# Reading the receptance of column units in place: one strided read on VectorE for one copy on ScalarE

## The chip, the cores and the metric

The kernel runs as one program on the 8 cores of one Trainium2 chip; each core takes 2 of the 16 images. The metric is the device time of the slowest core in microseconds. Engine names in the profile: PE is TensorE, PEld its weight loads, DVE VectorE, ACT ScalarE, POOL GpSimd, SP the engine that issues most DMAs.

## The reference, cut to what matters

The input x has 16 images of 192 channels and 56 x 56 places, all f32. A first block (pointwise and 13 x 13 depthwise convolution with batch norms, exact GELU) is followed by a vision-RWKV block: attention, then feed-forward. The change lies in attention:

```
xi  = omni(layernorm(tok))                 # 5x5 depthwise mixture
k, v, sr = xi @ wk.T, xi @ wv.T, sigmoid(xi @ wr.T)
v   = wkv(decay[0]/T, first[0]/T, k, v)                    # scan over places row by row
v2  = wkv(decay[1]/T, first[1]/T, k by column, v by column)  # scan over places column by column
tok = tok + gamma1 * ((sr * v2 back in row order) @ wo.T)
```

`wkv` is a recurrence over the T = 3136 places of an image, for each channel: a running maximum o, and two decayed sums p (of factor times v) and q (of factor), with output (A p + B v) / (A q + B). The second scan divides by its denominator and is multiplied by sigmoid(r) = 1 / (1 + exp(-r)). The kernel joins the two: it multiplies the denominator by (1 + exp(-r)), and divides once.

## The kernel before, in words

The stages follow each other with a barrier between them: `prepare`, `depthwise`, `omni` for attention, `attention`, `omni` for feed-forward, `feed_forward`. All of them keep their planes in HBM, and a stage loads what the one before stored.

In `attention` a core has two images of 192 channels. They are laid out as three tiles of 128 channels: the first 128 of one image, the two remainders of 64 together, and the first 128 of the other. There are four steps (`TILES + 1`). In step s PE and ACT make k, v and exp(-r) of tile s (`k_all`, `v_all`, `r_all`, each 3136 values for a channel, in row order), in 7 chunks of 448. The scans of a tile are cut into 7 row units and 7 column units of 448 places (`QT`); a column unit holds 8 columns of 56 places. In a step the 7 row units of tile s are mixed with the 7 column units of tile s-1 by a fixed list (`ROWS_AT`): three column units come first, then the two kinds are mixed. The last step has column units alone, and with them the projection out, the residual addition and the squares of image 0; image 1 comes behind.

Each engine walks over the same list of units, with its own order of operations written out by hand, and semaphores between the engines:

- ACT: the place of the running maximum that is carried on (L1400), the copy of k in column order for column units (L1409), evacuations of PE's projections between them (L1383, mixT_low and mixT_ends at L1373), the exponentials of the input factor (L1388) and the decay factor (L1394), the logarithm (L1421) of the denominator, then for the unit behind it the copy of r in column order (L1416, if that is a column unit), then the exponential of minus the logarithm (L1426), which is the reciprocal. Squares of tok (L1432) stand behind it.
- POOL: the exponents (L1498, L1504), the product of factor and v (L1514, which reads v in place, in column order for column units), the division by a product with the reciprocal (L1523), which is written to `r_all` in place in column units.
- DVE: three scans of a unit, two of them the sums (L1567) and one the running maximum of the unit two places on (L1557), the numerator (L1583), and the denominator: one operation in row units (L1593), and two in column units, the denominator itself (L1601, to PSUM, over the used decay factor) and its product with 1 + exp(-r) (L1604). L1604 reads ACT's copy `receptance_by_column` and writes to `input_factor`, where ACT's logarithm takes it up.

`part_of` gives a unit's piece of a tile in row order: for a column unit 8 runs of 56 elements, each 224 bytes from the one before. `grid` gives a contiguous piece of 448 the same two dimensions. The copy of r waits for the evacuation of the last chunk of r of its tile, and, as there is one buffer, for the product of the unit before (`d_done`).

Of the kernel before, what the change touches and what calls it, by code (L numbers as in the profile page):

```python
# [16 lines left out]
ALU = mybir.AluOpType  # L17
ACT = mybir.ActivationFunctionType
# [16 lines left out]
NCH = PJ // JC  # L35
TC = JC * PXC
NQ = NCH
# [4 lines left out]
QT = HW // NQ  # L42
# [1049 lines left out]
def attention(nc, B, keep, mix, y, sy, tok, sums_dst):  # L1092
# [13 lines left out]
    with ExitStack() as ctx:  # L1106
        m = Mem(nc, ctx)
# [11 lines left out]
        rS = m.sb("r_all", [128, RS, HW])  # L1119
# [10 lines left out]
        bank_read = m.sem("projection_evacuated")  # L1130
# [7 lines left out]

        O = [m.sb(f"run_max{u}", [128, 1 + QT]) for u in range(RING)]
        AX = m.sb("decay_exponent", [128, QT])  # L1140
        R = m.sb("receptance_by_column", [128, QT])
        A = [m.ps(f"decay_factor{u}") for u in range(2)]
        E = [m.sb(f"input_factor{u}", [128, QT]) for u in range(RING)]
        EV = [m.sb(f"input_times_v{u}", [128, QT]) for u in range(EVS)]
# [5 lines left out]
        decay_kept = m.sem("decay_in_psum")  # L1150
        run_started = m.sem("run_max_started")
        carry_done = m.sem("run_max_carried")
        receptance_ready = m.sem("receptance_by_column_ready")
        o_done = m.sem("run_max_done")
        a_arg = m.sem("decay_exponent_done")
        e_arg = m.sem("input_exponent_done")
# [6 lines left out]
        d_done = m.sem("denominator_done")  # L1163
# [5 lines left out]
        def need(eng, sem, value):  # L1169

            if value > 0:
                eng.wait_ge(sem, value)
# [50 lines left out]
        entry = {}  # L1223
# [15 lines left out]
        def finished(step):  # L1239

            pair, kind = divmod(step - 3, 3)
            return 2 * pair + kind if step >= 3 and kind < 2 else None
# [7 lines left out]
        def part_of(t, unit):  # L1250

            slot = unit.tile % t.shape[1]
            if unit.rows:
                return t[:, slot, unit.q * QT:(unit.q + 1) * QT].rearrange("p (a b) -> p a b", b=W)
            by_column = t[:, slot, :].rearrange("p (r w) -> p w r", r=W)
            return by_column[:, unit.q * QW:(unit.q + 1) * QW, :]

        def grid(t):
            return t[:, 0:QT].rearrange("p (a b) -> p a b", b=W)
# [105 lines left out]
        def _(act):  # L1365
            def mix(step, t, half):
                if t >= NCH or half >= turns(step):
                    return
                e = entry["turn", step, t, half]
                pair, kind = divmod(step, 3)  # L1370
                to = (x_low[:, low_slot(2 * pair + kind, t), :], x_end[:, t, :])[half]
                act.wait_ge(bank_ready, e + 1)
                act.activation(to, turned(bank(e), 128), ACT.Copy).then_inc(bank_read, 1)  # L1373
# [12 lines left out]
            def input_factor(unit):  # L1386
                act.wait_ge(e_arg, unit.count())
                act.activation(E[unit.slot][:, :], E[unit.slot][:, :], ACT.Exp).then_inc(e_exp, 1)  # L1388
# [19 lines left out]
                need(act, wkv_done, unit.count(RING))  # L1408
                act.activation(grid(E[unit.slot]), part_of(kS, unit), ACT.Copy).then_inc(kt_done, 1)  # L1409

            def receptance(unit):

                if unit is not None and not unit.rows:
                    act.wait_ge(bank_read, entry["project", unit.tile, NCH - 1, 2] + 1)
                    need(act, d_done, unit.count(1))
                    act.activation(grid(R), part_of(rS, unit), ACT.Copy).then_inc(receptance_ready, 1)  # L1416

            def log(unit):
                e = E[unit.slot][:, :]
                act.wait_ge(d_done, unit.count())  # L1420
                act.activation(e, e, ACT.Ln).then_inc(ln_done, 1)  # L1421
# [15 lines left out]
            for step in range(TILES + 1):  # L1437
                done = finished(step)
                rows = step < TILES
                if rows:  # L1440
                    for half in range(2):
                        mix(step, 0, half)
                if step == 0:
                    for half in range(2):
                        mix(step, 1, half)
                    for t in range(2):
                        for o in range(3):
                            evacuate(step, t, o)
                        for half in range(2):
                            mix(step, t + 2, half)  # L1450
                    carry(line[1])
                    input_factor(line[0])
                    decay_factor(line[0])
                for unit in steps[step]:
                    after, second = near(unit, 1), near(unit, 2)
                    carry(second)
                    column_k(second)
                    t = second.q if second is not None and second.rows and second.step == step else None
                    if t is not None:
                        evacuate(step, t, 0)  # L1460
                    if after is not None:
                        input_factor(after)
                    if t is not None:
                        evacuate(step, t, 1)
                    if after is not None:
                        decay_factor(after)
                    if t is not None:
                        evacuate(step, t, 2)
                    log(unit)
                    receptance(after)  # L1470
                    if t is not None:
                        mix(step, t + 2, 0)
                    invert(unit)
                    if t is not None:
                        mix(step, t + 2, 1)
                    if rows and step and unit.position == 0:
                        for half in range(2):
                            mix(step, 1, half)
                    if done is not None:
                        group = group_at(step, unit.position - 1)  # L1480
                        if group is not None:
                            squares(done, group)
                if done is not None:
                    if step == TILES:
                        squares(done, NCH - 2)
                    squares(done, NCH - 1)
# [52 lines left out]
        def _(dve):  # L1539
# [49 lines left out]
            def outputs(unit):  # L1589
                e = E[unit.slot]  # L1590
                dve.wait_ge(q_done, unit.count())
                if unit.rows:
                    dve.scalar_tensor_tensor(e[:, :], e[:, :], unit.bonus, Q, ALU.mult, ALU.add).then_inc(d_done, 1)  # L1593
                    numerator(unit)
                    keep_last(unit)
                    return

                numerator(unit)
                keep_last(unit)
                whole = A[unit.slot % 2][:, 0:QT]  # L1600
                dve.scalar_tensor_tensor(whole, e[:, :], unit.bonus, Q, ALU.mult, ALU.add).then_inc(bonus_done, 1)  # L1601
                dve.wait_ge(bonus_done, unit.tile * NQ + unit.q + 1)
                dve.wait_ge(receptance_ready, unit.tile * NQ + unit.q + 1)
                dve.scalar_tensor_tensor(e[:, :], R[:, :], 1.0, whole, ALU.add, ALU.mult).then_inc(d_done, 1)  # L1604

            def add_residual(image, group):
                if group == 0:
# [492 lines left out]
```

## Time and profile before

| what | us |
|---|---|
| median of 3 runs (lowest, highest) | 946.34 (942.34, 947.53) |
| the profiled execution | 943.2 |
| its span, slowest core (core 5), clock 0.859 | 941.3 |
| spans of the 8 cores | 929.4 to 941.3 |
| DVE busy in the span | 565.3 (60%) |
| ACT busy in the span | 514.5 (55%) |
| PE busy in the span | 665.3 (71%) |
| POOL busy in the span | 327.9 (35%) |

The span runs from the first to the last instruction of the slowest core, and the run's own time has 1.9 us around it. Busy shares are means over stages with different limits, so they say little of one stage. A row that ends in "idle before" tells how long the engine stood still ahead of this instruction and which instruction's signal ended that. Attention lies between about 322 and 597 us. In a view in order of time, ends of instructions overlap the next start, since engines are pipelined.

### The profile page before, as it was taken

To read this page: it belongs to the slowest core of one execution; us is meant where nothing else is said; L and a number is where in the kernel's file an instruction comes from. 1 tells how busy PE (TensorE), PEld (TensorE's weight loads), DVE (VectorE), ACT (ScalarE), POOL (GpSimd) and SP (SyncE) were. 2 spreads that over 40 slices of the span, in tenths; PEclk is the share of its full clock that TensorE was granted. 3 is DMA by queue.
4 is the path that set the end of the run, shared out by engine and by line. 5 is a ranking of instruction groups with operands and counts; after the bars stand their busy time and mean duration, and the time that the engine had idled before them with its cause. 6 is when DMAs were issued, how large, how long until landed. Compare 5 with 4: busy or idle time off the path is not lost. (4 is left out here: it accounts for less than half of the span.)

```text
span 941.3 us, 14229 instructions; the slowest of 8 cores (929.4 to 941.3 us)
## 1 busy us (share of the span) xinstructions
PE 665.3 (71%) x5310; PEld 523.8 (56%) x5310; DVE 565.3 (60%) x754; ACT 514.5 (55%) x1089; POOL 327.9 (35%) x306
## 2 busy tenths in 40 slices
PE   2982799971981595882772682187708999999997
PEld 2981688851871352221332582066707888888886
DVE  4513255565990078999999971299803555555554
ACT  1662356541641277797787884353504565656563
POOL 5401000000000067798888610630212353535252
PEclk9985799995996697897895886588957999999999
DMA  8875745233456914032000026576479900000000
GB/s 174 259 187 142 241 145 176 101 129 112 133 151 143 180 18 76 1 74 45 0 0 0 1 47 151 176 194 217 126 156 180 191 17 31 15 30 16 30 15 30
DMA packets 62508, 96.76 MB, mean 103 GB/s; under 512 B 9632, under 2 KB 45713, under 8 KB 62385
## 3 DMA queue, kind: packets, MB, share of 16 engines
q1 hardware_dynamic: 58810, 91.92, 37.8%
q0 software_dynamic: 1248, 3.65, 1.6%
q10 hardware_dynamic: 2381, 0.28, 0.4%
q8 instruction: 42, 0.69, 0.3%
q14 instruction: 27, 0.22, 0.1%
HBM read 60.61 MB, written 35.22 MB: 102 GB/s over the span
## 5 line engine op out<-in xcount | busy, mean ns | idle before, releaser
L1883 POOL TENSOR_TENSOR hidden_part<-hidden_whole,hidden_part 128x448 fp32r<-128x448 f32 x84 | 93.9, 1153 | 153.0 <-ACT hidden_part L1862 153.0
L256 PE MATMUL omni_ps<-conv_windows,conv_bands 114*56 114x112 f32 x1536 | 82.2, 266 | 30.8 <-DVE conv_windows L1019 29.5
L256 PEld LDWEIGHTS omni_ps<-conv_windows,conv_bands 114*56 114x56 f32 x1536 | 77.0, 133 | 38.7 <-issue 32.4
L1772 PE MATMUL f_out_ps<-hidden_part,ffn_wv_parts 128*128 128x448 f32 (+1 forms) x420 | 92.3, 375 | 0.7 <-POOL hidden_part L1883 0.7
L1772 PEld LDWEIGHTS f_out_ps<-hidden_part,ffn_wv_parts 128*128 128x128 f32 (+1 forms) x420 | 73.3, 180 | 14.7 <-POOL hidden_part L1883 5.4
L256 PE MATMUL dw_ps<-conv_windows,conv_bands 116*56 116x112 f32 (+1 forms) x1536 | 79.2, 261 | 0.0
L256 PEld LDWEIGHTS dw_ps<-conv_windows,conv_bands 116*56 116x56 f32 x1536 | 73.9, 131 | 9.0 <-ACT conv_out L833 7.3
L1918 DVE TENSOR_SCALAR hidden_whole<-f_hid_ps 128x448 f32<-128x448 f32 x84 | 52.2, 622 | 32.6 <-POOL hidden_part L1883 20.6
L1074 ACT ACTIVATE conv_out<-omni_ps 120x224 f32<-120x224 f32 x96 | 29.2, 377 | 65.3 <-PE omni_ps L256 39.5
L1322 PE MATMUL proj_ps<-mixT_ends,kvr_weights_ends 128*128 128x448 f32 x126 | 64.1, 592 | 0.0
L765 DVE COPY conv_bands<-dw_band_ps 128x512 f32<-128x512 f32 x42 | 27.4, 687 | 60.6 <-PE dw_band_ps L226 60.6
L1320 PE MATMUL proj_ps<-mixT_low,kvr_weights_low 128*128 128x448 f32 x84 | 43.1, 598 | 28.0 <-ACT k_all L1383 27.0
L1498 POOL TENSOR_TENSOR input_factor<-k_all,run_max 128x448 f32<-128x448 f32 x21 | 20.6, 979 | 117.5 <-DVE run_max L1557 117.4
L971 POOL MEMSET omni_zero<- 128x1 f32 x2 | 0.2, 98 | 174.2 <-POOLq L639 129.0
L1514 POOL TENSOR_TENSOR input_times_v<-input_factor,v_all 128x448 f32<-128x448 f32 x42 | 52.4, 1249 | 18.3 <-ACT input_factor L1388 18.0
L1015 DVE TENSOR_TENSOR conv_windows<-conv_windows,omni_scale 108x1024 f32<-108x1024 f32 x48 | 56.5, 1216 | 1.7 <-DMA conv_windows<-inside 1.7
L1019 DVE TENSOR_TENSOR conv_windows<-conv_windows,omni_shift 108x1024 f32<-108x1024 f32 x48 | 56.4, 1216 | 0.0
L1336 PE MATMUL out_ps<-attention_out_weights,r_all 128*112 128x193 f32 x112 | 32.7, 378 | 32.2 <-POOL r_all L1523 18.2
L477 PE MATMUL pw_ps<-pointwise_weights,conv_bands 97*112 97x192 f32 x224 | 39.8, 341 | 18.5 <-DMA conv_bands<-x 18.5
L1772 PE MATMUL f_hid_ps<-ffn_mixT_part,ffn_wk_high 128*128 128x448 f32 x168 | 50.8, 383 | 0.0
L833 ACT ACTIVATE conv_out<-dw_ps,dw_bias 120x112 f32<-120x112 f32 x96 | 26.2, 358 | 43.9 <-PE dw_ps L256 43.9
L1862 ACT ACTIVATE hidden_part<-hidden_whole 128x448 fp32r<-128x448 f32 x84 | 48.7, 580 | 2.7
(206 smaller groups left out, 1613.7 us busy)
## 6 DMA issues: line engine op xcount, KB each, us to landing
conv_windows<-x_pointwise SPq DMA_DIRECT2D x48, 208.0 KB
conv_windows<-y_gelu SPq DMA_DIRECT2D x28, 288.0 KB
conv_windows<-tok SPq DMA_DIRECT2D x24, 288.0 KB
x_pointwise<-conv_windows SPq DMA_DIRECT2D x8, 672.0 KB
y_gelu<-conv_out SPq DMA_DIRECT2D x48, 112.0 KB
att_mix<-conv_out SPq DMA_DIRECT2D x48, 112.0 KB
ffn_mix<-conv_out SPq DMA_DIRECT2D x48, 112.0 KB
ffn_mix<-ffn_mix SPq DMA_DIRECT2D x8, 672.0 KB
```

What stands on the lines that cost most here:

```text
L256: mm = pe.matmul(bank[half * HALF:half * HALF + TP, :, :, lo:hi], bands[0:ROWS[k], at:at + TP], windows[0:ROWS[k], :, half * SETS + q // S ...
L477: mm = pe.matmul(ps[n % NB][0:PXC, q * C:(q + 1) * C], xin[b][0:rows, at:at + PXC], wpw[0:rows, k, :], start=(k == 0), stop=(k == KT - 1))
L1015: dve.tensor_mul(v, v, table(scale, b)).then_inc(scaled, 1)
L1019: dve.tensor_sub(v, v, table(shift, b)).then_inc(centred, 1)
L1320: pe.matmul(to[:, 0:TC], keep.w_low[:, o, 0:LOW], low[kind // 2], start=True, stop=False)
L1322: pe.matmul(to[:, 0:TC], keep.w_end[:, o, part * 128:(part + 1) * 128], x_end[:, t, :], start=False, stop=True).then_inc(bank_ready, 1)
L1336: pe.matmul(to, att[0][:, PXC * j:PXC * (j + 1)], keep.wo[:, 0, :], start=True, stop=False)
L1514: pool.tensor_tensor(grid(EV[unit.n % EVS]), grid(E[unit.slot]), part_of(vS, unit), ALU.mult).then_inc(ev_done, 1)
L1772: return pe.matmul(bank, rounded(w), rounded(x), start=start, stop=stop)
L1862: act.activation(rounded(kk[n % 2][0][:, h, :]), whole[h % KW], ACT.Copy).then_inc(kh_ready, 1)
L1883: pool.tensor_tensor(rounded(kk[n % 2][1][:, h, :]), whole[h % KW], kk[n % 2][0][:, h, :], ALU.subtract).then_inc(kl_ready, 1)
L1918: dve.tensor_scalar_max(whole[h % KW], hidden_bank(n, h)[:, 0:TC], 0.0).then_inc(relu_done, 1)
```

## The change

DVE's product in column units reads `r_all` in place through `part_of` and writes `input_factor` through `grid`. It waits for the evacuation of the last chunk of r (`bank_read`) instead of the copy. ACT's copy, its buffer of 1792 bytes in each partition and its semaphore go, and with it ACT's wait for `d_done`.

```
-        R = m.sb("receptance_by_column", [128, QT])
...
-        receptance_ready = m.sem("receptance_by_column_ready")
...
-            def receptance(unit):
-
-                if unit is not None and not unit.rows:
-                    act.wait_ge(bank_read, entry["project", unit.tile, NCH - 1, 2] + 1)
-                    need(act, d_done, unit.count(1))
-                    act.activation(grid(R), part_of(rS, unit), ACT.Copy).then_inc(receptance_ready, 1)
...
                     log(unit)
-                    receptance(after)
                     if t is not None:
                         mix(step, t + 2, 0)
                     invert(unit)
...
                 dve.wait_ge(bonus_done, unit.tile * NQ + unit.q + 1)
-                dve.wait_ge(receptance_ready, unit.tile * NQ + unit.q + 1)
-                dve.scalar_tensor_tensor(e[:, :], R[:, :], 1.0, whole, ALU.add, ALU.mult).then_inc(d_done, 1)
+                dve.wait_ge(bank_read, entry["project", unit.tile, NCH - 1, 2] + 1)
+                dve.scalar_tensor_tensor(grid(e), part_of(rS, unit), 1.0, grid(whole), ALU.add, ALU.mult
+                                         ).then_inc(d_done, 1)
```

## Rows read from the trace of the kernel before

**Rows 1.** Busy time of each engine in three stretches: start:end, length, then engine busy (instructions), clock, DMA.

```profile
362.00:402.00 40.00, 25.92 (x84) 8.63 (x84) 35.45 (x48) 30.77 (x59) 31.08 (x30) 0.79 0.02 4
402.00:549.10 147.10, 84.76 (x252) 46.13 (x250) 144.73 (x186) 120.36 (x241) 119.93 (x114) 0.81 0.11 20
549.10:578.10 29.00, 21.56 (x129) 21.11 (x128) 14.38 (x18) 25.38 (x82) 1.15 (x1) 0.91 0.40 97
```

**Rows 2.** Waits of DVE, 362 to 549.1 us: engine, line, releaser, us in total, times, longest.

```profile
DVE sums_state L1567 <- POOL input_times_v L1514: 2.1, 1, 2.1
DVE sums_state L1567 <- ACT decay_factor L1394: 1.0, 1, 1.0
DVE run_max L1557 <- ACT input_factor L1409: 0.9, 1, 0.9
```

**Rows 3.** Groups of DVE by form: names, shapes, count, busy us, mean ns, idle before.

```profile
L772 DVE TENSOR_TENSOR dw_sums<-dw_sums,conv_out 120x1024 f32<-120x1024 f32 x11 | 13.4, 1215 | 0.0
L1604 DVE SCALAR_TENSOR_TENSOR input_factor<-receptance_by_column,decay_factor 128x448 f32<-128x448 f32 x21 | 13.0, 621 | 0.7
...
L1612 DVE TENSOR_TENSOR residual_pairs<-out_ps,residual_pairs 112x386 f32<-112x386 f32 x14 | 11.1, 835 | 1.6 <-PE out_ps L1337 1.6
...
L784 DVE TENSOR_REDUCE dw_sums_of_half<-dw_sums 120x128 f32<-120x1024 f32 x2 | 3.7, 1868 | 0.0
```

**Rows 4.** The same view for ACT.

```profile
L1426 ACT ACTIVATE input_factor<-input_factor 128x448 f32<-128x448 f32 x42 | 24.1, 574 | 0.5
...
L1416 ACT ACTIVATE receptance_by_column<-r_all 128x448 f32<-128x448 f32 x21 | 21.7, 1033 | 0.0
L1432 ACT ACTIVATE tok_squares<-residual_pairs 112x192 f32<-112x192 f32 x28 | 14.9, 531 | 2.1
...
L1400 ACT ACTIVATE run_max<-run_max 128x1 f32<-128x1 f32 x36 | 7.0, 195 | 0.0
```

**Rows 5.** DVE in order of time: start, us, line, operation, names, idle before and releaser.

```profile
372.38 1.10 DVE L1567 TENSOR_TENSOR_SCAN sums_state<-decay_factor,input_times_v 128x448 f32<-128x448 f32 x1 [2.11 <-POOL input_times_v L1514]
...
382.75 1.16 DVE L1567 TENSOR_TENSOR_SCAN sums_state<-decay_factor,sums_state,input_factor 128x448 f32<-128x448 f32 x1 [1.02 <-ACT decay_factor L1394]
...
387.92 1.15 DVE L1557 TENSOR_TENSOR_SCAN run_max<-sums_state,run_max,input_factor 128x448 f32<-128x448 f32 x1 [0.86 <-ACT input_factor L1409]
```

**Rows 6.** ACT in order of time.

```profile
367.69 0.56 ACT L1421 ACTIVATE input_factor<-input_factor 128x448 f32<-128x448 f32 x1
368.16 1.01 ACT L1416 ACTIVATE receptance_by_column<-r_all 128x448 f32<-128x448 f32 x1
369.08 0.56 ACT L1426 ACTIVATE input_factor<-input_factor 128x448 f32<-128x448 f32 x1
...
377.42 0.53 ACT L1373 ACTIVATE mixT_low<-proj_ps 128x448 f32<-128x448 f32 x1
...
381.59 0.55 ACT L1383 ACTIVATE v_all<-proj_ps 128x448 f32<-128x448 f32 x1 [2.75 <-PE proj_ps L1322]
382.03 0.64 ACT L1394 ACTIVATE decay_factor<-decay_exponent,wkv_decay 128x448 f32<-128x448 f32 x1
...
384.92 1.03 ACT L1416 ACTIVATE receptance_by_column<-r_all 128x448 f32<-128x448 f32 x1
```

**Rows 7.** POOL in order of time.

```profile
369.78 1.13 POOL L1523 TENSOR_TENSOR v_all<-input_times_v,input_factor 128x448 f32<-128x448 f32 x1 [1.61 <-ACT input_factor L1426]
...
388.52 1.13 POOL L1514 TENSOR_TENSOR input_times_v<-input_factor,v_all 128x448 f32<-128x448 f32 x1 [0.37 <-ACT input_factor L1388]
...
392.53 1.38 POOL L1514 TENSOR_TENSOR input_times_v<-input_factor,v_all 128x448 f32<-128x448 f32 x1
```

**Rows 8.** PE in order of time.

```profile
378.00 1.76 PE L1317 MATMUL proj_ps<-mixT_low,kvr_weights_low 128*64 128x448 f32 x4 [4.32 <-ACT mixT_low L1373]
```

**Rows 9.** The end of attention: DVE's last column product, and SP's stores behind it.

```profile
547.96 0.62 DVE L1604 SCALAR_TENSOR_TENSOR input_factor<-receptance_by_column,decay_factor 128x448 f32<-128x448 f32 x1
...
578.10 5.30 SPq L146 DMA_DIRECT2D tok<-mix_low_and_ends  x4
```

## The prediction

> **What bounds the kernel now.** I read the profile from the outside in: the stretches of the span first, then what the busiest engine of the touched stretch waits for, then the order of instructions around each wait. The attention stage is the only one that the change touches. The view by stretches [rows 1] shows that it is bound by VectorE (DVE): from 402.0 to 549.1 us DVE is busy for 144.73 of 147.10 us, while ACT has 120.36, POOL 119.93 and PE 84.76. From 362 to 402 us DVE has 35.45 of 40. The waits of DVE from the first column unit's scans to the last one's end are three in all: 2.1 us for a product of POOL, 1.0 us for ACT's decay factor, 0.9 us for ACT's copy of k [rows 2]. None of them is later than 388 us [rows 5]. So through nearly all of the stage a microsecond added to DVE is a microsecond on the end, and one taken from ACT is worth something only where one of these three waits hangs on it.
>
> Behind DVE's last column unit (its last product starts at 547.96) ACT computes the logarithm, the reciprocal and then a row of squares, and SP issues the last image's stores from 578.10, when these are done [rows 9]. The next stage loads what is stored here, and feed-forward what that stage makes. That tail starts at the same point of the same order as before, so it is shifted with DVE's last unit and neither grows nor shrinks. Nothing behind it has slack that could swallow a shift: all later stages are started by data of this one. I count the shift of DVE's last product fully.
>
> **What goes: ACT's 21 copies of r.** One takes 1033 ns, 21.7 us in all [rows 4]. As ACT is busy for 120 of 147 us in the bound stretch [rows 1] and DVE waits for nothing there, the 17 or so copies there are worth nothing: they lie beside DVE's scans. What late means after they are gone: ACT then stands longer in its wait for DVE's product, which it does already.
>
> The three waits of DVE are different, and each hangs on a copy.
>
> First, the scan at 372.38 had waited 2.11 us [rows 5] for POOL's product of the first column unit. POOL was behind its division at 369.78, and that had waited 1.61 us for ACT's reciprocal [rows 7], which started at 369.08, behind the copy of 368.16, while its logarithm had started at 367.69 and taken 0.56 [rows 6]. Without the copy the reciprocal can start when the logarithm has ended, at 368.25: 0.8 us earlier. The chain behind it (division, product) has no other condition, since POOL was idle. Gain 0.8, and 1.3 us of the wait stay.
>
> Second, the scan at 382.75 had waited 1.02 us [rows 5] for the decay factor of 382.03, which stood in ACT's order behind v's evacuation at 381.59; this waited 2.75 us for a projection of PE [rows 6], and PE had waited 4.32 us until 378.00 for mixT_low [rows 8], which ACT wrote at 377.42, behind the next copy of r. That chain comes 0.8 us earlier by the first step, 0.8 more by the copy ahead of it, and later by what one DVE product grows (0.3, below): 1.3 us in all. DVE itself arrives 0.8 minus two grown products, about 0.2 us, earlier. The wait closes: gain 1.0.
>
> Third, the running maximum at 387.92 had waited 0.86 us for ACT's copy of k [rows 5], and ahead of that copy in ACT's order is the copy of r at 384.92, 1.03 us [rows 6]. It goes, and all of ACT's chain is 1.3 us earlier as well. Gain 0.9.
>
> Sum of the gains: 2.7 us. Not more than 4.0, the whole of rows 2, can be had from ACT's side.
>
> **What is added: a strided read of DVE, 21 times.** The product L1604 reads a contiguous copy today, 621 ns [rows 3]. Afterwards it reads r in place: runs of 56 elements, each 224 bytes from the one before, f32. Its other operand in PSUM and its output stay contiguous, and the order on DVE stays. The wait it now has instead of the one on the copy is on an evacuation of the tile before, done a step earlier, so it costs nothing. What the trace does not show is this instruction, so I bound its price.
>
> The nearest DVE rows read SBUF at a step of 64 bytes. The reduction L784 reads in such steps the very tile of 1024 elements that the addition L772 reads and writes contiguously: 1868 ns against 1215 [rows 3], so 0.64 ns more for each element, or 0.29 us for 448. The residual addition L1612 has a strided SBUF operand and output, with a contiguous one in PSUM as here: 835 ns for 386 elements; L1604 cut to 386 elements at 1.03 ns each would be 557 (my estimate from L1604 and L772: (1215-621)/576 = 1.03 ns per element). That is 0.72 ns more for each, or 0.32 us for 448, and it has a strided write beside the read.
>
> The other end is ACT, which does show the step of 224 bytes: 1033 ns for the very read that moves to DVE, against 574 for a contiguous 448 [rows 4]: 0.46 us more. ACT also has a step of 64 bytes, in its squares: 531 ns for 192. With one element at 195 ns as the fixed part [rows 4], that is 1.75 ns for an element at 64 bytes and 1.87 at 224, only 7% more. So the wider step should change DVE's price little: 0.29 to 0.32, and by that ratio a little more. I take 0.31 us, between the two and on the upper side, a product of about 930 ns. The lower end is zero (DVE would read at L1604's 621 ns; below nothing is excluded, since no read of the same count can be quicker than the contiguous one), the upper is ACT's 0.46. A row between: POOL's product reads v in place in column units and takes 1.38 against 1.13 us in row units [rows 7], 0.25 more.
>
> The Trainium skill has a rule on this (SBUF — State Buffer, the note on "cachelines" under the port tables): SBUF is read in lines of 16 bytes, and a read that goes to a new line each time pays. It speaks against this change, and the rows agree that there is a penalty on both engines. By that rule, a line is new at 64 as at 224 bytes, so the sum would be the one I take.
>
> **The sum.** 21 x 0.31 = 6.5 us more on DVE, minus 2.7 of closed waits: +3.8 us. Against the profiled execution: 943.2 + 3.8 = 947.0 us (its span 941.3 becomes 945.1). That execution lies 3.1 us under the median of the three runs, 946.34; carried to the median: 950.1 us. Differences under 0.5%, 4.7 us, can hardly be told from no change here.
>
> **The rivals.**
> (a) The strided read costs what it costs ACT, 0.46 us or more. Then 21 x 0.46 - 2.7 = +7.0 us: 953.3 us, slower by 0.7%. For it: the only row with this very step is ACT's, and it pays double. Against it: DVE's own rows at 64 bytes are cheaper than double. It decides from a price of (4.7 + 2.7) / 21 = 0.35 us, a product of 0.97 us. That is near my value, so it has weight.
> (b) The strided read is free, since r's reads alternate with a PSUM operand, or 224 bytes suit the memory better than 64. Then only the waits count: -2.7 us, 943.6 us. Against it: L784 and L1612 [rows 3]. For it: no row of DVE has the step of 224 bytes. The Trainium skill (VectorE: DVE Perf Modes, on the fallback mode of one element a cycle) says that fp32 and odd strides work there as anything else does, one result a cycle; by that the product would stay as it is and this case would hold. L784 of this trace speaks against it, with 1.82 ns for an element.
> (c) ACT's relief reaches DVE at the first wait alone, because PE's projections do not come earlier with mixT_low. Then the sum is 6.5 - 0.8 = +5.7 us, 952.0 us, just over the half per cent. For it: the chain behind the second wait goes over three engines. Against it: PE was idle for 4.32 us ahead of it [rows 8], so it can start whenever it is told to. With all 4.0 us of waits closed it would be +2.5, 948.8.
> (d) A gain over 4.7 us would need ACT to bind where DVE shows no wait, or DVE's other instructions to be quicker once ACT reads SBUF less. Rows 1 and 2 leave only 4.0 us of waits to be had, so I give this little.
>
> **How the numbers follow.** Forecast (price 0.25 to 0.35): 0.50. Rival (a): 0.25. Rival (b), with prices below 0.25: 0.15. Rival (c): 0.05. Rival (d) or a measurement astray: 0.05. The forecast is the likeliest: 950.1 us, its own range 948.5 to 951. The range of 8 in 10 reaches from just under (b) to just over (a): 943 to 954. Slower by over 0.5%: (a) and (c), less what their own scatter leaves within, 0.28. Faster by over 0.5%: 0.06. The rest, 0.66, within 0.5%.
>
> **What would show it.** In the changed profile: L1604's answering line at about 930 ns (621 refutes the price from below, over 1000 from above); no ACT line with receptance_by_column, and ACT about 21.7 us less busy; DVE's waits after 362 us one of about 1.3 us and no more; the tail of squares as long as before; spans of all cores later by the same few microseconds. The prediction is wrong if DVE shows new waits for ACT or POOL between 402 and 549 us, if POOL's or ACT's own instructions grow, or if the shift at the end of attention does not reach the end of the kernel.

## The result, and the profile after

The change makes the kernel slower by a little: 948.02 us against 943.55 us, medians of 20 runs each, ratio 1.0048 with an interval of 1.0035 to 1.0061. That is +4.5 us (3.3 to 5.8). A second comparison in another batch gave 1.0056 (1.0035 to 1.0077). The three runs of before known at the time of the prediction had a median of 946.34; the twenty taken now have 943.55.

The changed kernel's view by stretches, for the two stretches that answer to [rows 1]: start:end, length, then busy time of PE, PEld, DVE, ACT and POOL.

```profile
366.10:406.10 40.00, 27.78 (x86) 9.16 (x86) 37.88 (x49) 29.01 (x58) 32.14 (x32) 0.83 0.01 2
406.10:558.20 152.10, 84.20 (x248) 46.68 (x248) 149.74 (x185) 107.14 (x221) 118.75 (x114) 0.79 0.10 19
```

The stretch that DVE bounds is 152.1 us long instead of 147.1, and DVE is as full in it as before (149.74 us). ACT has 107.14 us instead of 120.36, and nobody gained by that. The waits of DVE in the whole of it:

```profile
DVE sums_state L1557 <- POOL input_times_v L1504: 1.3, 1, 1.3
DVE run_max L1547 <- ACT input_factor L1407: 0.2, 1, 0.2
```

[Rows 2] had three waits, 4.0 us in all; two are left, 1.56 us. In order of time they answer to [rows 5]:

```profile
375.68 1.10 DVE L1557 TENSOR_TENSOR_SCAN sums_state<-decay_factor,input_times_v 128x448 f32<-128x448 f32 x1 [1.33 <-POOL input_times_v L1504]
...
390.58 1.15 DVE L1547 TENSOR_TENSOR_SCAN run_max<-sums_state,run_max,input_factor 128x448 f32<-128x448 f32 x1 [0.23 <-ACT input_factor L1407]
```

2.11 us became 1.33, 1.02 is gone, and 0.86 became 0.23: 2.43 us closed. The product of column units, which answers to L1604 in [rows 3], in the view of groups by form:

```profile
L1594 DVE SCALAR_TENSOR_TENSOR input_factor<-r_all,decay_factor 128x448 f32<-128x448 f32 x21 | 20.8, 991 | 0.7
```

991 ns instead of 621, so 0.370 us more, 21 times. In order of time the last one and the addition behind it:

```profile
556.79 0.98 DVE L1594 SCALAR_TENSOR_TENSOR input_factor<-r_all,decay_factor 128x448 f32<-128x448 f32 x1
557.69 1.57 DVE L1603 TENSOR_TENSOR residual_pairs<-out_ps,residual_pairs 112x386 f32<-112x386 f32 x2
```

From start to next start it is 0.90 us. Before, the last product started at 547.96 [rows 9] and the addition at 548.49: 0.53.

To compare two executions, whose cores come to attention at different times, I count from DVE's first instruction in attention to SP's store of the last image. Those of before begin and end at these (578.10 in [rows 9]), in order of time:

```profile
323.15 0.06 DVE L1552 MEMSET run_max<- 128x1 f32 x1 [28.53 <-ACT k_all L1383]
```

and of after:

```profile
327.25 0.06 DVE L1542 MEMSET run_max<- 128x1 f32 x1 [29.38 <-ACT k_all L1381]
```

```profile
587.41 5.29 SPq L146 DMA_DIRECT2D tok<-mix_low_and_ends  x4
```

So 254.95 us became 260.16, +5.2. From there to the end both have the same, 363.20 and 363.19 us. Attention alone holds the whole difference; of the 9.3 us between the two profiled spans 4.1 had arisen before it, where the two kernels are the same. All eight cores of an execution are in its trace, and they do the same work, so the distance can be read eight times: 254.70 to 255.32 us before (mean 254.96), 259.54 to 260.16 after (mean 259.88). That is +4.9 us, with no overlap; the slowest core alone gives 0.3 more.

### The profile page after: what moved, and what is told of

Read it like the earlier page. It is cut to its first block and busy times, and to the rows that moved or that the text cites. A ratio compares the mean times of both kernels' runs of the same rounds, so it can differ in the third digit from the quotient of the medians.

```text
span 950.6 us, 14187 instructions; the slowest of 8 cores (935.3 to 950.6 us)
## 1 busy us (share of the span) xinstructions
PE 668.5 (70%) x5310; PEld 527.6 (55%) x5310; DVE 573.3 (60%) x754; ACT 499.2 (53%) x1068; POOL 327.8 (34%) x306
## 5 line engine op out<-in xcount | busy, mean ns | idle before, releaser
L477 PEld LDWEIGHTS pw_ps<-pointwise_weights,conv_bands 97*112 97x112 f32 x224 | 39.5, 188 | 25.7 <-issue 25.5
```

The lines of the kernel that those rows point to most:

```text
L477: mm = pe.matmul(ps[n % NB][0:PXC, q * C:(q + 1) * C], xin[b][0:rows, at:at + PXC], wpw[0:rows, k, :], start=(k == 0), stop=(k == KT - 1))
```

## The experiments

All are compared with the kernel before, run on the same chip. "To the store" is the distance just defined, in the profiled execution, first on its slowest core, then as the mean and the range of its eight cores. On the slowest core repetitions differ by up to 0.8 us, in the mean by less than 0.1. "The change again" and "rows_first again" are the same kernels taken a second time.

| kernel | against before, interval | to the store, us | eight cores, us |
|---|---|---|---|
| before | | 254.95 | 254.96 (254.70 to 255.32) |
| the change | 1.0048 (1.0035 to 1.0061) | 260.16 | 259.88 (259.54 to 260.16) |
| the change again | 1.0056 (1.0035 to 1.0077) | 260.21 | 259.83 (259.49 to 260.28) |
| read_alone | 1.0080 (1.0046 to 1.0115) | 261.95 | 261.65 (261.27 to 262.03) |
| copy_gone2 | 0.9966 (0.9949 to 0.9982) | 252.25 | 252.25 (251.98 to 252.44) |
| by_column | 1.0017 (0.9997 to 1.0038) | 256.42 | 256.25 (255.83 to 256.48) |
| in_runs | 0.9979 (0.9964 to 0.9994) | 252.25 | 252.50 (252.21 to 253.34) |
| rows_first | 0.9969 (0.9955 to 0.9982) | 252.34 | 252.51 (252.17 to 253.07) |
| rows_first again | 0.9978 (0.9963 to 0.9994) | 253.12 | 252.52 (252.29 to 253.12) |
| add_pairs | 1.0100 (1.0081 to 1.0119) | 264.50 | 264.29 (262.63 to 265.22) |
| both | 1.0075 (1.0050 to 1.0099) | 261.40 | 261.35 (260.39 to 261.88) |
| pairs_aligned | 0.9959 (0.9943 to 0.9975) | 252.08 | 251.81 (250.42 to 252.10) |

**The two halves of the change.** First DVE's strided read alone, an edit of the kernel before:

```
-                dve.scalar_tensor_tensor(e[:, :], R[:, :], 1.0, whole, ALU.add, ALU.mult).then_inc(d_done, 1)
+                dve.wait_ge(bank_read, entry["project", unit.tile, NCH - 1, 2] + 1)
+                dve.scalar_tensor_tensor(grid(e), part_of(rS, unit), 1.0, grid(whole), ALU.add, ALU.mult
+                                         ).then_inc(d_done, 1)
```

> DVE reads r in place as in the changed kernel, but ACT still makes its copy, which nobody reads. Theory A (DVE's length counts one to one, and ACT's copy is worth only what it closes of three waits): 21 x 0.37 = +7.8 us against before, the three waits of 2.1, 1.0 and 0.9 us nearly as they were (the second and third may shrink by what DVE comes later): +7 to +7.8. Theory B (the stretch has slack for part of DVE's growth, and ACT's relief was worth little): +4 to +5, as much as the whole change.

It came to +7.0 us at the store (+6.7 over the eight cores), and +7.6 by the ratio (4.3 to 10.9). Two of its three waits:

```profile
DVE sums_state L1567 <- POOL input_times_v L1514: 2.1, 1, 2.1
DVE run_max L1557 <- ACT input_factor L1409: 0.6, 1, 0.6
```

The first wait is untouched (2.1), the third is 0.6 instead of 0.9; the second, in order of time, is 0.65 instead of 1.02, since DVE comes to both later. DVE's growth counts one to one, less what those two waits give: theory A.

Then the copy's removal alone, as an edit of the changed kernel: DVE reads a contiguous buffer of ones, so the factor of the receptance is left out.

```
+            dve.memset(R[:, :], 1.0).then_inc(decay_kept, 1)
...
-                dve.scalar_tensor_tensor(grid(e), part_of(rS, unit), 1.0, grid(whole), ALU.add, ALU.mult
-                                         ).then_inc(d_done, 1)
+                dve.scalar_tensor_tensor(e[:, :], R[:, :], 1.0, whole, ALU.add, ALU.mult).then_inc(d_done, 1)
```

> ACT's copy is gone, and DVE's product reads one contiguous buffer of ones in place of r: this leaves out the factor of the receptance. Theory A: the product is at 620 ns, the three waits of 4.0 us shrink to about 1.3 to 1.6: -2.4 to -2.7 us against before. Theory B (ACT's copies cost nothing at the end): 0 within the interval. Theory C (ACT's 21.7 us are worth more than the waits show): below -4.

-2.70 us at the store, -3.2 by the ratio (-4.8 to -1.7): ACT's 21.7 us are worth what they close of DVE's waits. Its waits from 355 us on, other than those for PE at the end:

```profile
DVE sums_state L1559 <- POOL input_times_v L1505: 1.3, 1, 1.3
DVE sums_state L1559 <- ACT decay_factor L1393: 1.1, 2, 0.9
```

The first wait stays with 1.3 us, as forecast, and the run of the maximum waits for ACT no more. Of the two waits for the decay factor the longer, 0.9, lies ahead of the first column unit's scans, where the kernel before has one of 0.94 as well. The shorter is what is left of the second wait, 0.15 us:

```profile
379.45 1.16 DVE L1559 TENSOR_TENSOR_SCAN sums_state<-decay_factor,sums_state,input_factor 128x448 f32<-128x448 f32 x1 [0.15 <-ACT decay_factor L1393]
```

The halves do not add up to the whole: over the eight cores they give +6.7 and -2.7, together +4.0, and the change has +4.9. The waits account for it. In the mean of the cores read_alone closes 1.0 us of the three waits (DVE comes later), copy_gone2 2.6 us (ACT comes earlier), and both edits together 2.7: nearly 1.0 us of waits can be closed by either edit, but only once.

**What a step costs.** Two kernels, called ladders, put single products of 448 elements ahead of attention, while DVE idles there, each product with another step or run. Two of the first ladder's products, with steps of 8 and of 224 bytes:

```
+            link(dve.scalar_tensor_tensor(two(e0), runs(112, 2), 1.0, two(a0), ALU.add, ALU.mult))
...
+            link(dve.scalar_tensor_tensor(two(e0), runs(1, 56), 1.0, two(a0), ALU.add, ALU.mult))
```

> The kernel before, with fifteen more instructions of DVE and five of ACT ahead of attention's work; they write only to buffers that are written again later. Twelve of DVE's are the product of column units, 448 f32 elements each, with other steps of the strided operand: 4, 8, 16, 32, 64, 128, 224, 240 and 256 bytes, then 224 with the other operand in SBUF, then a contiguous read with a strided output, then the read in runs of 8 neighbours with PSUM and output strided. Theory A (the price is one of a read from a new place in memory, whatever the step): about 620 ns up to 8 bytes, a rise until 16 or 32, and then 990 ns for all of 32 to 256. Theory B (the price depends on how the step falls on the memory, 224 bytes being a bad or good one): 64 bytes about 900 as L784 suggests (0.64 ns more for each element), 224 bytes 990, and 240 or 256 different from both by 50 ns or more. ACT's: an exponential from PSUM written contiguously about 545 ns; written with a step of 224 bytes 545 if writes are free, up to 1035 if they cost what reads cost; copies read at 64 and 224 bytes 1.0 and 1.03 us.

In order of time, with start and us; the steps of the read are 8, 16, 32, 64, 224, 240 and 256 bytes, and the last line reads contiguously and writes with a step of 224:

```profile
298.11 0.62 DVE L1579 SCALAR_TENSOR_TENSOR input_factor<-r_all,decay_factor 128x448 f32<-128x448 f32 x1
298.77 0.95 DVE L1580 SCALAR_TENSOR_TENSOR input_factor<-r_all,decay_factor 128x448 f32<-128x448 f32 x1
299.75 0.95 DVE L1581 SCALAR_TENSOR_TENSOR input_factor<-r_all,decay_factor 128x448 f32<-128x448 f32 x1
300.74 0.90 DVE L1582 SCALAR_TENSOR_TENSOR input_factor<-r_all,decay_factor 128x448 f32<-128x448 f32 x1
...
302.60 0.97 DVE L1584 SCALAR_TENSOR_TENSOR input_factor<-r_all,decay_factor 128x448 f32<-128x448 f32 x1
303.61 0.95 DVE L1585 SCALAR_TENSOR_TENSOR input_factor<-r_all,decay_factor 128x448 f32<-128x448 f32 x1
304.60 0.90 DVE L1586 SCALAR_TENSOR_TENSOR input_factor<-r_all,decay_factor 128x448 f32<-128x448 f32 x1
...
306.55 0.98 DVE L1588 SCALAR_TENSOR_TENSOR v_all<-r_all,decay_factor 128x448 f32<-128x448 f32 x1
```

Up to 8 bytes 0.62, from 16 on 0.90 to 0.97. Theory A holds for the size of the matter (a threshold, reached at 16 bytes, and no growth behind it), and B for a rest of 0.07 us: 64 and 256 bytes cost 0.28 us, 16, 32 and 240 cost 0.33, 224 costs 0.35. With the second operand in SBUF and not in PSUM the product at 224 bytes takes 0.98 as well, so it is not PSUM that matters there. I had not expected the last line: a strided output costs DVE as much, 0.98. ACT's five: an exponential of PSUM written contiguously, in runs of 8, and with a step of 224 bytes; then copies read at 64 and 224 bytes.

```profile
308.58 0.54 ACT L1444 ACTIVATE k_all<-decay_factor 128x448 f32<-128x448 f32 x1 [15.46 <-DVE input_factor L1589]
309.15 0.54 ACT L1446 ACTIVATE k_all<-decay_factor 128x448 f32<-128x448 f32 x1
309.73 0.99 ACT L1449 ACTIVATE k_all<-decay_factor 128x448 f32<-128x448 f32 x1
310.75 0.95 ACT L1451 ACTIVATE k_all<-r_all 128x448 f32<-128x448 f32 x1
311.74 1.02 ACT L1453 ACTIVATE k_all<-r_all 128x448 f32<-128x448 f32 x1
```

> The kernel before with eleven more instructions of DVE and three of ACT ahead of attention's work. The first ladder gave 620 ns at steps of 4 and 8 bytes, 950 at 16 and 32, 900 at 64, 128 and 256, 950 at 240, 970 at 224, and 980 for a strided output behind a contiguous read. Expected here by theory A (each read from a new line of 16 bytes pays, with a small part that depends on the step): step 12 bytes about 870 (three of four reads are in a new line), 48 bytes 950, 192 bytes 900 to 950, 512 bytes 900. Reads in runs: of 8 neighbours (32 bytes) 620, of 4 (16 bytes) 620, of 2 about 700. By theory B (the pattern of the access costs, not the line): runs of 8 cost something too. PSUM read with a step of 224 bytes: 620 if only SBUF pays. SBUF written in runs of 8: 620. ACT: reads of PSUM with that step 545 ns, written contiguously or in runs of 8; a copy from SBUF in runs of 8 about 575.

The second ladder, with steps of 12, 48 and 512 bytes; SBUF read in runs of 8 and of 2 neighbours; PSUM read with a step of 224 bytes; SBUF written in runs of 8:

```profile
305.01 0.75 DVE L1570 SCALAR_TENSOR_TENSOR input_factor<-r_all,decay_factor 128x448 f32<-128x448 f32 x1
305.79 0.93 DVE L1571 SCALAR_TENSOR_TENSOR input_factor<-r_all,decay_factor 128x448 f32<-128x448 f32 x1
...
307.69 0.90 DVE L1573 SCALAR_TENSOR_TENSOR input_factor<-r_all,decay_factor 128x448 f32<-128x448 f32 x1
308.63 0.62 DVE L1574 SCALAR_TENSOR_TENSOR input_factor<-r_all,decay_factor 128x448 f32<-128x448 f32 x1
...
309.94 0.62 DVE L1576 SCALAR_TENSOR_TENSOR input_factor<-r_all,decay_factor 128x448 f32<-128x448 f32 x1
310.59 0.62 DVE L1577 SCALAR_TENSOR_TENSOR input_factor<-r_all,decay_factor 128x448 f32<-128x448 f32 x1
311.24 0.62 DVE L1579 SCALAR_TENSOR_TENSOR k_all<-r_all,decay_factor 128x448 f32<-128x448 f32 x1
```

```profile
311.90 0.54 ACT L1440 ACTIVATE k_all<-decay_factor 128x448 f32<-128x448 f32 x1 [13.86 <-DVE k_all L1579]
312.47 0.54 ACT L1442 ACTIVATE k_all<-decay_factor 128x448 f32<-128x448 f32 x1
```

Runs of 8 and even of 2 cost nothing (0.62), nor does a step in PSUM (0.62), nor a write in runs of 8; 12 bytes cost 0.75, somewhat over a third of the full price, where I had expected 0.87. ACT reads PSUM with the step in 0.54 us (both lines), whether it writes contiguously or in runs.

**Three ways to have neither copy nor strided read.** by_column lets ACT write r in column order as it takes it out of PSUM, and POOL writes its quotients elsewhere (the edits of this and the next two kernels are against the changed one, and cut to the instruction that matters):

```
...
+                    act.activation(free(r_by_column(step), [[1, 8], [W, W]], 8 * t),
+                                   bank(e)[:, 0:TC].rearrange("p (r w) -> p r w", w=W), ACT.Exp, scale=-1.0
...
```

> ACT's evacuation of r from PSUM writes it in column order at once (448 elements with a step of 224 bytes in the output), so nobody copies it and DVE reads contiguously; POOL's quotients go to other buffers, in the order as before. If writes with a step are free for ACT: evacuations of r stay at 545 ns, and the kernel is at -2.4 to -2.7 us against before, about 7 us under the changed one. If they cost as reads do (1035 ns): 21 evacuations longer by 0.49, on ACT, which has slack in that stretch; then -1.5 to -2.5 us, and a loss where an evacuation holds up PE and through it DVE in the first step (28 us of which DVE idles): up to +2.

```profile
L1386 ACT ACTIVATE r_all<-proj_ps 128x448 f32<-128x448 f32 x21 | 21.2, 1009 | 14.4 <-PE proj_ps L1326 14.4
```

1009 ns instead of 545: the strided write pays, DVE's product is at 620 again, and the store comes 1.5 us later than before (1.3 over the eight cores); the ratio is not clear of 1. In the first step DVE waits for these evacuations: 5.1, 4.8 and 1.2 us, where the kernel before has 4.7, 4.3 and 0.9. in_runs changes the order of that one instruction, `[[W, W], [1, 8]]` with PSUM as `p w r`:

> As by_column, but ACT writes its evacuation of r in runs of 8 neighbours and reads PSUM with a step of 224 bytes. If PSUM reads with a step are free for ACT: evacuations of r at 545 ns instead of 1009, DVE's product at 620, no copy: -2.4 to -2.7 us against before, some 7 us under the changed kernel. If they cost: as by_column, +1 to +2 against before.

```profile
L1386 ACT ACTIVATE r_all<-proj_ps 128x448 f32<-128x448 f32 x21 | 11.4, 543 | 10.4 <-PE proj_ps L1326 10.4
```

543 ns, and the store 2.7 us earlier than before (2.5 over the eight cores). rows_first leaves the layout as in the change and lets DVE's product walk row by row, so r is read in runs of 8 and the step falls on PSUM; POOL's division reads the numerator with that step:

```
...
-                dve.scalar_tensor_tensor(grid(e), part_of(rS, unit), 1.0, grid(whole), ALU.add, ALU.mult
+                dve.scalar_tensor_tensor(rows_first(e), part_of(rS, unit).rearrange("p w r -> p r w"), 1.0,
+                                         grid(whole).rearrange("p w r -> p r w"), ALU.add, ALU.mult
...
```

> The changed kernel with DVE's product of column units walking row by row: r read in runs of 8 neighbours, PSUM read with a step of 224 bytes, the result written contiguously in that order; POOL's division then reads the numerator with a step of 224 bytes and writes in runs of 8. If runs of 8 and PSUM steps are free for DVE: the product at 620 ns, POOL's 21 divisions longer by 0.2 us (1148 to about 1350) with POOL not the bound: -2 to -2.7 us against before, 6 to 7 under the changed one. If DVE pays for the step in PSUM: the product at 900 to 1000, and +4 to +5 as the changed kernel.

```profile
L1602 DVE SCALAR_TENSOR_TENSOR input_factor<-r_all,decay_factor 128x448 f32<-128x448 f32 x21 | 13.0, 620 | 0.7
```

```profile
L1519 POOL TENSOR_TENSOR r_all<-input_times_v,input_factor 128x448 f32<-128x448 f32 x21 | 28.5, 1355 | 7.6 <-ACT input_factor L1420 7.6
```

DVE is back at 620 ns, and POOL pays 1355 instead of 1150 ns on an engine that nobody waits for there. It is faster than before, and so than the change, by both of its comparisons, and 2.5 us under before over the eight cores.

**The rule elsewhere.** The residual addition reads and writes with a step of 64 bytes. add_pairs, an edit of the kernel before, takes two neighbouring places in one instruction; both joins it to rows_first:

```
-                for jp in (2 * group, 2 * group + 1):
...
+                t = Y[image][:, :, 0:CY, 1 + 2 * group:3 + 2 * group]
+                dve.tensor_tensor(t, both_ps[0:PXC, :, 0:2 * CY].rearrange("p n (q c) -> p q c n", q=2), t, ALU.add
...
```

> The kernel before with one other edit, which tests the rule from the ladders where a neighbour is at hand. The residual addition (386 elements with a step of 64 bytes in operand and output, 835 ns, 28 times) is done for two neighbouring places at once, as runs of 2 elements: 772 elements, 14 times, and PE fills both banks ahead of it. If two reads in a line are enough to cost nothing, and PSUM steps are free: one takes 772 x 1.04 + 150 = about 955 ns instead of two of 835, so 0.7 us less; seven of them lie in the stretch that DVE bounds, and the tail behind is bounded by ACT's squares: -4 to -5 us, with up to 1 us lost where the first squares of the last image wait. If runs of two still cost for reads and writes together (1.7 ns each): about 1450 ns, -1 us. If the lost overlap of PE and DVE counts in the tail: 0 to +3.

> rows_first (the product row by row) and add_pairs together. If both lie on DVE's bound they add up: -2.7 and -4 to -5, so -6 to -8 us against before.

Both expectations missed: +9.4 and +7.1 us by the ratio. The right case for add_pairs was the last one, the lost overlap of PE and DVE, but its "0 to +3" was too small by a factor of three. Four of add_pairs' additions, two beside the last units and two of the tail:

```profile
515.38 0.93 DVE L1612 TENSOR_TENSOR residual_pairs<-out_ps,residual_pairs 112x772 f32<-112x772 f32 x1
...
521.44 1.50 DVE L1612 TENSOR_TENSOR residual_pairs<-out_ps,residual_pairs 112x772 f32<-112x772 f32 x1
...
560.67 1.45 DVE L1612 TENSOR_TENSOR mix_low_and_ends<-out_ps,mix_low_and_ends 112x772 f32<-112x772 f32 x1 [3.03 <-PE out_ps L1338]
565.14 0.96 DVE L1612 TENSOR_TENSOR mix_low_and_ends<-out_ps,mix_low_and_ends 112x772 f32<-112x772 f32 x1 [3.03 <-PE out_ps L1338]
```

They take 0.93 and 1.50 us in turn. The places are 1 and 2, 3 and 4, 5 and 6: elements 1 and 2 lie in one line of 16 bytes, 3 and 4 do not. The price follows the lines one by one. The time was lost elsewhere: in the tail DVE waited 21.3 us for PE, which could not fill one bank while DVE read the other (3.03 us ahead of each, where the kernel before has 0.47 ahead of each of its twice as many), and ACT's squares with them, 10.2 us. PE's products for one group take some 2.7 us at 2.4 GHz (granted clock 1.00 there), and these now stand in a row with DVE's addition and not beside it. pairs_aligned keeps the pairs only where both conditions hold (groups 0, 2 and 4 of the first image):

```
+            return image == 0 and group in (0, 2, 4)
```

> rows_first, and the residual addition of two neighbouring places in one only for groups 0, 2 and 4 of the first image, which lie in the stretch that DVE bounds, and whose two neighbours share 16 bytes (add_pairs: 0.95 us for these, 1.50 us for groups whose neighbours do not, and 21 us of lost overlap of PE and DVE in the tail, which this kernel leaves alone). If the line of 16 bytes is the rule: three additions of 0.95 us in place of six of 0.84, -0.6 us each from start to next start, -1.8 us under rows_first, if DVE does not wait for PE's second bank; so -4 to -4.7 us against before. Rival: the second bank comes late as once in add_pairs (1.5 us), and nothing or a loss of 1 us is left.

```profile
530.68 0.94 DVE L1616 TENSOR_TENSOR residual_pairs<-out_ps,residual_pairs 112x772 f32<-112x772 f32 x1
...
543.96 0.96 DVE L1616 TENSOR_TENSOR residual_pairs<-out_ps,residual_pairs 112x772 f32<-112x772 f32 x1 [1.50 <-PE out_ps L1342]
```

0.94 and 0.96 us, but the third of them waits 1.50 us for the second bank. 0.9959 is the lowest ratio of all, 3.9 us under before. Beside it rows_first had 0.9978, and the two intervals overlap, so the run times do not show that the pairs themselves gain. The eight cores do: all lie below the sixteen of rows_first (250.42 to 252.10 against 252.17 to 253.12). The gain is small, 0.3 us by the medians (252.02 against 252.37 and 252.33), where three pairs at -0.6 were to give 1.8: the wait of 1.50 takes most of it.

The two repetitions. The change again came to 1.0056, inside what was expected of it, with DVE's product at 990 ns on the slowest core; rows_first again came to 0.9978.

> The changed kernel once more, beside the two below: +0.35% to +0.61% against before, as its first comparison gave, with DVE's product at 990 ns.

> rows_first beside it on the same chip: -0.2% to -0.4% against before.

## Why the prediction was right or wrong, point by point

**What bounds: right.** DVE bounds the stretch after as before, and there are no new waits in it. Everything behind attention only shifts: 363.20 and 363.19 us from the store to the end.

**The 17 copies of ACT in the bound stretch are worth nothing: right**, shown by copy_gone2, where all 21 go for 2.7 us. ACT's busy time fell by 15.3 us in the whole span (514.5 to 499.2), not by the 21.7 that the prediction named as a sign: ends of instructions overlap the next start, and the reciprocal has to wait for its logarithm. At one place where a copy stood, the two started 1.40 us apart (375.55 and 376.95); now they start 0.61 apart (379.21 and 379.82), so this copy gives back 0.79 us of ACT's time and not its 1.03.

**The three waits, 2.7 us: right.** Over the eight cores the three closed by 0.78, 1.02 and 0.88 us, 2.7 in all; on the slowest core, whose rows stand above, by 2.43. There the first left 1.33 us for the 1.3 predicted, and the second closed. The third kept 0.23: the prediction let ACT's whole chain come 1.3 us earlier there, and then the copy's place besides. In order of time, ACT's evacuation of r and its copy of k:

```profile
387.60 0.54 ACT L1381 ACTIVATE r_all<-proj_ps 128x448 f32<-128x448 f32 x1 [2.06 <-PE proj_ps L1320]
...
389.49 1.05 ACT L1407 ACTIVATE input_factor<-k_all 128x448 f32<-128x448 f32 x1
```

Counted from DVE's first instruction of attention, the evacuation of v is 1.22 us earlier than before (384.47 against 381.59 [rows 6]), but that of r only 0.51 (before: 384.01, after waiting 1.35 us for PE). Between them lies one projection of PE. The view by stretches shows its two halves, after and then before:

```profile
384.40:386.10 1.70, 1.70 (x6) 0.30 (x5) 1.70 (x4) 1.07 (x2) 0.45 (x2) 0.50 0.00 0
386.10:387.50 1.40, 1.40 (x5) 0.77 (x4) 1.40 (x2) 0.00 (x0) 1.40 (x2) 0.65 0.00 0
```

```profile
381.50:383.00 1.50, 1.50 (x6) 0.32 (x5) 0.47 (x2) 1.08 (x2) 1.13 (x2) 0.61 0.00 0
383.00:384.00 1.00, 1.00 (x6) 0.63 (x5) 1.00 (x2) 0.00 (x0) 0.74 (x1) 1.00 0.00 0
```

The granted clock was 0.50 and 0.65 for it in the changed kernel, 0.61 and 1.00 before: what PE began earlier it did mostly at 1.2 GHz and not at 2.4. So 0.7 us of ACT's relief went to PE's clock, for which the prediction had no step. The other cores of the same execution show that it is the clock. On core 7, whose attention starts at 319.04, the clock had returned earlier; the stretch that answers to the first of the four above (57.15 us behind the start), and the evacuation of r:

```profile
376.19:377.89 1.70, 1.70 (x8) 0.66 (x5) 1.70 (x4) 0.94 (x2) 0.45 (x2) 1.00 0.00 0
```

```profile
377.91 0.54 ACT L1381 ACTIVATE r_all<-proj_ps 128x448 f32<-128x448 f32 x1 [0.78 <-PE proj_ps L1320]
```

The evacuation stands 58.87 us behind the start, 1.5 earlier than on core 5, and DVE does not wait there at all. Of the eight cores three kept some of the third wait, 0.17 to 0.23 us. Where the clock comes back differs between the cores of one execution, and what decides that is open.

**The price of the strided read: the step that failed, by its size.** The term was 0.31 us, at most 0.35 in the forecast's own case; measured 0.370. The argument carried rows with a step of 64 bytes over to 224 because ACT's two steps differ by 7% only. But the 7% was the ratio of whole times for an element (1.75 and 1.87 ns), and it was laid on the extra of 0.29. A contiguous element takes ACT (574-195)/448 = 0.85 ns, so ACT's extra grew from 0.90 to 1.02, by 13%. Laid on DVE's whole time, 7% gives (0.62 + 0.29) x 1.07 = 0.97, and that is what the ladder measured. The ladder shows that 64 bytes is a cheap step for DVE: 0.28 there, 0.35 at 224, in a stretch where ACT and POOL stand still. The 0.29 from L784 was right for its own step. The remaining 0.02 appear only among the other engines' work; what makes them is open. The price of rival (a), ACT's 0.46, is not reached: DVE and ACT pay different prices for the same read. By the line that the prediction drew between forecast and (a), 0.35, the price still fell on (a)'s side. The term becomes 21 x 0.37 = 7.8 instead of 6.5.

**The sum.** 7.8 - 2.7 = +5.1, against +4.9 at the store over the eight cores and +4.5 by the medians (3.3 to 5.8), where +3.8 was forecast. So the change lies between the forecast and rival (a), at the half per cent that divided "no difference to be told" from "slower", and the interval of its ratio is clear of 1. That the time of 948.0 comes within 2.1 us of the forecast 950.1 is in part luck: two errors had opposite signs. The base was 2.8 us too high, 946.34 for the 943.55 of twenty runs, and the change was put too low. From the right base the sum as it stood would have said 947.4, and with the price as measured 948.6. The time lies just under the forecast's own range, 948.5 to 951.

**The sign of all cores** (later by the same few microseconds) did not show in the spans: between the two profiled executions they moved by -1.7 to +14.5 us. It did show in the distance to the store, which takes out what had arisen before attention.

**Rival (b), a free strided read,** falls for 224 bytes, and so do both of its reasons: with the other operand in SBUF the product takes 0.98, and 224 bytes cost more than 64. The Trainium skill (VectorE: DVE Perf Modes, Mode 1× (REGULAR)) says of the fallback mode that fp32, odd strides and PSUM operands all work in it, with one result a cycle. Read as a statement on time, it holds here for a step in PSUM (0.62), not for one in SBUF: 0.97 us at 224 bytes. The measurement decides.

**The rule of lines** (the Trainium skill, SBUF — State Buffer, the note on "cachelines"): lines of 16 bytes, and two hits in one line hide the access. This case agrees, with 0.62 us at a step of 8 bytes, 0.95 at 16, 0.62 for runs of two, and 0.94 against 1.50 for pairs in one line and across two. That "a new line is a new line", as the prediction used it, is true to 0.07 us of 0.28 to 0.35.

**Rival (c),** the relief at the first wait alone, falls: the second wait closed. **Rival (d)** falls with copy_gone2: all that the removal of the copies alone gives is 2.7 us.

## What to carry to other kernels

Ask of a removed copy not which engine gets rid of it but which gets the access pattern: a copy on an engine with slack can be worth its 21.7 us there, because it takes a step off the engine that bounds (7.8 us here, against 2.7 of waits). Before moving a transposed read, look which of the operands can carry the step: here PSUM carried it for nothing, reads of SBUF in runs of two or more neighbours in a line cost nothing either, and the same edit with its loops exchanged went from +4.5 to about -2.5 us. And price a step from a row with this very step, on this very engine; a row with another one can be off by a quarter (0.28 at 64 bytes, 0.35 at 224). Where a ratio is borrowed from another engine, ask whether it is one of whole times or of the extra.

## What the runs showed of the hardware

- DVE, f32, 448 elements: SBUF read with a step of up to 8 bytes 0.62 us, 12 bytes 0.75, 16 and 32 bytes 0.95, 48 bytes 0.93, 64, 128, 192, 256 and 512 bytes 0.90, 240 bytes 0.95, 224 bytes 0.97, and 0.99 beside other engines' work. A strided write costs as much (0.98), and a write in runs of 8 nothing.
- A step of 224 bytes in PSUM costs neither DVE (0.62) nor ACT (0.54) anything.
- ACT pays 0.99 instead of 0.54 us for a strided write, and 0.54 in runs of 8.
- POOL, f32, 448 elements: written with a step of 224 bytes (the quotients of column units) 1150 ns, contiguously (those of row units) 1139; read with that step and written in runs of 8 (rows_first) 1355.
- In one execution the cores' granted clocks return from 0.50 to 1.00 at different places of the same work: in the changed kernel core 7 has 1.00 from 57.15 to 58.85 us behind the start of attention, core 5 has 0.50. The two halves of a projection take 1.76 and 1.86 us at the lower level, 0.97 and 1.02 at the upper.
- A pair of neighbours that straddles a multiple of 16 bytes costs 0.56 us more for 386 pairs than one that does not.
